# A four-layer graph network on one core: the first quad weighed ahead of additions, and three row stages that divide, scale or turn ahead of taking results

### What is the reference?

```python
x = layernorm(x + L0(x)); x = layernorm(x + L1(x)); x = layernorm(x + L2(x)); x = layernorm(x + L3(x))
# L1: attention with 8 heads over edges
k, q, v = x @ Wk.T + bk, x @ Wq.T + bq, x @ Wv.T + bv
att = ((q[dst] + edge_weight * rel_att) * k[src]).sum(-1) / sqrt(dk)
e = exp(att - segment_max(att, dst)[dst]); w = e / segment_sum(e, dst)[dst]
h = relu(segment_sum(w * (v @ rel_msg)[src], dst))
# L3: 4 heads, then one head on the projected heads, then a gated recurrent unit
z = lrelu(h @ fc_W.T); e = lrelu((a_src[src] + a_dst[dst]) * pd * edge_w) * m_w   # softmax as above
x = lrelu(concat(heads)); x = lrelu(gat_layer(x, out_fc_W, ...))
r, zg = sigmoid(ir + hr), sigmoid(iz + hz); n = tanh(in_ + r * hn)
x = lrelu((1 - zg) * n + zg * h)
```

### What does the change do?

In `attend`, the wait for the exponentials and the weighing of the first quad move ahead of most of the late additions and of the fade; the block numbers of the late additions are loaded later in the quad form; in the wide form the scores move ahead of the last two early additions. In the first norm, scaling trails the sums by a group, turning runs ahead, and results are taken three steps later and in halves of a group. In the output projection `scores` trails `divide` by two groups, and in the gated unit `divide` runs one group earlier.

```diff
@@ attend, vector: fade_sums
                             ch.finish()
-                            dve.wait_ge(exps, m.n + 1)
@@ attend, vector: slot
-                            if l.there:
-                                late = blocks(mybir.EngineType.DVE, l.n * CH + LATE * UT, CH - LATE * UT)
-                                if by_quad:
-                                    weigh(l, 2)
+                            def late_blocks():
+                                return blocks(mybir.EngineType.DVE, l.n * CH + LATE * UT, CH - LATE * UT)
+                            if l.there and not by_quad:
+                                late = late_blocks()
+                            if l.there and by_quad:
+                                weigh(l, 2)
                             if m.there:
                                 scan_ends(m)
+                            if l.there and by_quad:
+                                late = late_blocks()
...
                             if c.there and by_quad:
                                 scores(c, 0)
+                            if l.there and wide:
+                                add_late(13)
+                            if m.there:
+                                dve.wait_ge(exps, m.n + 1)
+                                weigh(m, 0)
                             if l.there and by_quad:
                                 add_late(3)
                             if l.there and wide:
-                                add_late(13, 14, 15)
+                                add_late(14, 15)
                             if m.there:
                                 ks = blocks(mybir.EngineType.DVE, m.n * CH, LATE * UT)
                                 fade_sums(m, ks)
-                                weigh(m, 0)
...
                                     if wide:
-                                        add(5, 6, 7)
+                                        add(5)
+                            if c.there and wide:
+                                scores(c, 3)
+                            if m.there and wide:
+                                add(6, 7)
                             if c.there and by_quad:
                                 scores(c, 2)
-                            if c.there:
+                            if c.there and not wide:
                                 scores(c, 3)
@@ first norm (l1n), vector
-                            bs = gs[g]
-                            dve.wait_ge(mm, g + 1)
-                            dve.tensor_tensor(kvq[:, bs[0]:bs[-1] + 1, :], ps_o[:, 0:len(bs), 0:KQ],
+                            for k, bs in enumerate(halves(g)):
+                                dve.wait_ge(mm, half_of[g] + k + 1)
+                                dve.tensor_tensor(kvq[:, bs[0]:bs[-1] + 1, :], ps_o[:, 2 * k:2 * k + len(bs), 0:KQ],
...
+                        for k in range(N + 3):
+                            if k < N:
...
+                                norm_sums(dve, c, n, bs)
+                            if 0 <= k - 1 < N:
+                                norm_scale(dve, c, n, gs[k - 1], k - 1)
+                            if k == 1:
...
+                            if k >= 3:
+                                outputs(k - 3)
@@ first norm, scalar
+                        for k in range(N + 2):
+                            if k < N:
+                                norm_root(act, n, gs[k], k)
+                            if 0 <= k - 1 < N:
+                                norm_rows(act, n, gs[k - 1], k - 1)
+                            if k >= 2:
+                                copy(k - 2)
@@ first norm, tensor
+                        turn(1)
+                        for g in range(N):
                             pe.wait_ge(copied, g + 1)
-                            wait(pe, taken, g)
+                            for k, bs in enumerate(halves(g)):
+                                if g:
+                                    pe.wait_ge(taken, half_of[g - 1] + k + 1)
...
+                            if g + 2 < N:
+                                turn(g + 2)
@@ output projection (l3o), vector
-                        for g in range(N + 1):
+                        divide(0)
+                        for g in range(1, N + 2):
                             if g < N:
                                 divide(g)
-                            if g:
-                                scores(g - 1)
+                            if g >= 2:
+                                scores(g - 2)
@@ gated unit (gru), vector
+                        divide(0)
                         for k in range(N + 2):
-                            if k < N:
-                                divide(k)
+                            if k + 1 < N:
+                                divide(k + 1)
                             if 0 <= k - 1 < N:
                                 before_new(k - 1)
```

More of the change, by code:

```diff
@@ L1716, in gnn_program, with halves @@
                 gs = groups(4)
+                N = len(gs)
+                half_of = [2 * g for g in range(N)]
+                def halves(g):
+                    return [gs[g][k:k + 2] for k in range(0, len(gs[g]), 2)]
                 with phase() as block:
@@ L1724, in outputs @@
                         def outputs(g):
-                            bs = gs[g]
-                            dve.wait_ge(mm, g + 1)
-                            dve.tensor_tensor(kvq[:, bs[0]:bs[-1] + 1, :], ps_o[:, 0:len(bs), 0:KQ],
[L1728 to L1736, removed]
+                            for k, bs in enumerate(halves(g)):
+                                dve.wait_ge(mm, half_of[g] + k + 1)
+                                dve.tensor_tensor(kvq[:, bs[0]:bs[-1] + 1, :], ps_o[:, 2 * k:2 * k + len(bs), 0:KQ],
+                                                  b_all[:].unsqueeze(1).to_broadcast([P, len(bs), KQ]), ALU.add)\
+                                    .then_inc(taken, 1)
+                        for k in range(N + 3):
+                            if k < N:
+                                bs = gs[k]
+                                x = X[:, bs[0]:bs[-1] + 1, :].rearrange("p b d -> p (b d)")
+                                link(dve.scalar_tensor_tensor(x, acc[:, bs[0] * D:(bs[-1] + 1) * D], 0.0, x, ALU.max, ALU.add))
+                                norm_sums(dve, c, n, bs)
+                            if 0 <= k - 1 < N:
+                                norm_scale(dve, c, n, gs[k - 1], k - 1)
+                            if k == 1:
                                 dve.wait_ge(l1_in, 16 * (7 + H1))
@@ L1752, in _ @@
                                 dve.sem_inc(weights, 1)
-                            else:
-                                outputs(g - 1)
-                        outputs(len(gs) - 1)
+                            if k >= 3:
+                                outputs(k - 3)
                     @block.scalar
@@ L1761, in copy @@
                             act.wait_ge(turned, g + 1)
-                            wait(act, mm, g - 1)
+                            if g >= 2:
+                                act.wait_ge(mm, half_of[g - 1])
                             act.copy(flat(xt[:, g % 2, :, :], len(gs[g])), ps_x[:, g % 2, 0:k]).then_inc(copied, 1)
-                        for g, bs in enumerate(gs):
-                            norm_root(act, n, bs, g)
-                            if g:
-                                copy(g - 1)
-                            norm_rows(act, n, bs, g)
-                        copy(len(gs) - 1)
+                        for k in range(N + 2):
[5 more added lines that the diff above has]
+                                copy(k - 2)
                     @block.tensor
@@ L1785, in _ @@
                         pe.wait_ge(weights, 1)
-                        for g, bs in enumerate(gs):
-                            if g + 1 < len(gs):
-                                turn(g + 1)
+                        turn(1)
+                        for g in range(N):
                             pe.wait_ge(copied, g + 1)
-                            wait(pe, taken, g)
-                            for u in range(len(bs)):
-                                ins = pe.matmul(ps_o[:, u, 0:KQ], lhsT=xt[:, g % 2, u, :], rhs=w_all[:], start=True, stop=True)
-                            ins.then_inc(mm, 1)
+                            for k, bs in enumerate(halves(g)):
+                                if g:
+                                    pe.wait_ge(taken, half_of[g - 1] + k + 1)
+                                for u in range(2 * k, 2 * k + len(bs)):
+                                    ins = pe.matmul(ps_o[:, u, 0:KQ], lhsT=xt[:, g % 2, u, :], rhs=w_all[:], start=True, stop=True)
+                                ins.then_inc(mm, 1)
+                            if g + 2 < N:
+                                turn(g + 2)
                     @block.sync
@@ L1799, in _ @@
                             v = slice(bs[0], bs[-1] + 1)
-                            sp.wait_ge(taken, g + 1)
```

(1 more changed line is left out.)

### Where does the old version spend its time?

One profiled execution on the slowest core, in us unless ns is written; L12 is line 12 of the kernel. 1 busy time (PEld: TensorE's weight loads), 2 busy tenths in 40 slices (PEclk: granted clock), 3 DMA queues, 4 the chain that ended last, 5 costly groups with the idle time before them and its releaser, 6 DMA issues. The chain is left out here.

```text
span 3910.6 us, 57844 instructions
## 1 busy us (share of the span) xinstructions
PE 2510.9 (64%) x11073; PEld 1902.6 (49%) x11074; DVE 2288.4 (59%) x5939; ACT 1065.7 (27%) x2839; POOL 2114.1 (54%) x2382
## 2 busy tenths in 40 slices
PE   3355554456666638888859638888888545566554
PEld 2344444256656535655538425555555434445432
DVE  5655555367777754444439676666666545555433
ACT  0344444200000015444420434545454200000011
POOL 0577777076676606777750035555554047777600
PEclk9556566666666657787879768888888766655566
DMA  9566667266665613444427156666676034444500
GB/s 188 172 226 229 221 231 204 68 190 187 190 188 180 180 21 113 118 115 117 115 87 241 50 167 206 214 206 213 204 218 178 19 92 130 134 131 129 111 0 17
DMA packets 365511, 586.58 MB, mean 150 GB/s; under 512 B 111888, under 2 KB 197201, under 8 KB 361745
## 3 DMA queue, kind: packets, MB, share of 16 engines
q1 hardware_dynamic: 267809, 314.48, 26.6%
q0 software_dynamic: 93760, 250.83, 23.1%
q10 hardware_dynamic: 3872, 20.48, 1.6%
HBM read 438.05 MB, written 153.91 MB: 151 GB/s over the span
## 5 line engine op out<-in xcount | busy, mean ns | idle before, releaser
L1075 POOL DMA_INDIRECT l3e_gat<-t_z,l3e_idx x416 | 407.6, 980 | 295.3 <-PE l3e_ps_o L1154 173.0
L1154 PE MATMUL l3e_ps_o<-l3e_gat,l3e_hot 128*128 128x258 f32 x1664 | 506.2, 452 | 88.1 <-DVE l3e_gat L2382 73.1
L1075 POOL DMA_INDIRECT l1e_gat<-t_kv,l1e_idx x416 | 405.4, 975 | 180.1 <-issue 116.4
L1974 POOL DMA_INDIRECT t_msg<-l2m_msg,l2m_idx x416 | 408.6, 982 | 129.0 <-issue 81.2
L776 POOL DMA_INDIRECT l0e_gat<-t_hr,l0e_idx x416 | 413.5, 994 | 112.7 <-issue 92.7
L1075 POOL DMA_INDIRECT l3f_gat<-t_zo,l3f_idx x416 | 405.4, 975 | 123.7 <-issue 109.4
L1154 PEld LDWEIGHTS l3e_ps_o<-l3e_gat,l3e_hot 128*128 128x128 f32 x1664 | 348.2, 224 | 213.7 <-ACT l3e_gat L2388 99.4
L1267 DVE TENSOR_TENSOR work<-work,l3e_ps_o 128x516 f32 x416 | 287.1, 690 | 189.1 <-PE l3e_ps_o L1154 179.6
L2388 ACT ACTIVATE l3e_gat<-l3e_gat 128x128 f32<-128x128 f32 x1248 | 366.9, 389 | 0.0
L951 PE MATMUL l0e_ps_o<-l0e_gat,l0e_hot 128*128 128x128 f32 x832 | 189.6, 399 | 243.3 <-ACT l0e_gat L970 242.6
L951 PEld LDWEIGHTS l0e_ps_o<-l0e_gat,l0e_hot 128*128 128x128 f32 x832 | 161.9, 290 | 282.3 <-issue 224.3
(11 more groups left out here) (492 smaller groups left out, 4748.1 us busy)
## 6 DMA issues: line engine op xcount, KB each, us to landing
t_msg<-l0e_blank SPq DMA_DIRECT2D x26, 1056.0 KB, 4.7
t_hot<-l0e_hot SPq DMA_DIRECT2D x104, 256.0 KB
t_hot_t<-l0e_hot_t SPq DMA_DIRECT2D x104, 256.0 KB
l1e_hot_t<-t_hot_t SPq DMA_DIRECT2D x104, 256.0 KB, 3.2
l1e_hot<-t_hot SPq DMA_DIRECT2D x104, 256.0 KB, 2.8
l2m_hot_t<-t_hot_t SPq DMA_DIRECT2D x104, 256.0 KB
l3e_hot<-t_hot SPq DMA_DIRECT2D x104, 256.0 KB, 2.7
l3f_hot<-t_hot SPq DMA_DIRECT2D x104, 256.0 KB, 2.9
```

What stands on the lines that cost most here:

```text
L1075: pool.indirect_dma_start(out=gat[:, p, u, :], out_offset=None, in_=table, in_offset=bass.IndirectOffsetOnAxis(ap=idx[:, p, u:u + 1], axis ...
L1154: ins = pe.matmul(ps_o[:, b + k, 0:banks_w], lhsT=lhs, rhs=gat[:, m.r, u, k * banks_w:(k + 1) * banks_w], start=True, stop=True)
L1974: pool.indirect_dma_start(out=t_msg, out_offset=bass.IndirectOffsetOnAxis(ap=idx[:, q, u:u + 1], axis=0), in_=msg[:, q, u, :], in_offset=N ...
```

### What were the times without the change?

| | |
|---|---|
| median of 3 runs | 3910.51 us (3907.79 to 3918.66) |
| the profiled execution's own time | 3912.45 us |
| its span in the profile | 3910.6 us, 57844 instructions |
| PE / DVE / POOL / ACT busy | 64% / 59% / 54% / 27% |
| mean granted TensorE clock | 0.709 of full speed |

### What happened to the run time?

The kernel now needs 6.0% less time.

The changed kernel takes 3675.68 us (median of 4 runs, 3671.53 to 3676.57) against 3912.68 us for the kernel before on the same chip: a ratio of 0.9397, 95% interval 0.9382 to 0.9412. That is 237 us less; the forecast was 173 us less, and its range ended at 3690.

What follows compares the result with a forecast made beforehand. No single engine bounds the touched stages; each waits on a loop through three engines. 55 + 30 + 15 + 65 + 15 = 180 us off 3910.5, less a little for waits returning elsewhere, gave 3738 us, range 3690 to 3805.

Steps and rivals of the forecast that it cites:

- the shares taken of those waits: Row stages: 4.5 of 6.3 us over 12 steps, two thirds of the projection's wait, a third of the norm's.
- the right mechanism: Row stages: TensorE turns group g+1 before multiplying group g, so the multiply waits for VectorE's newest division.
- 55 us in the gated unit: Gated unit: 4.5 of TensorE's 6.3 us idle a step for the division goes, over 12 steps, about 55 us.
- 30 in the projection: Output projection: two thirds of VectorE's 46.2 us wait goes, 30 us.
- 15 in the norm: First norm: a third of VectorE's 41.0 us wait goes, 15 us, because its matmuls themselves are long.
- The limit that the forecast expected: Gated unit: with the division a group earlier, TensorE's own transposes and matmuls become the limit.
- The early weighing in the 4-head attention: Four-head attention: 2.5 of TensorE's 2.96 us wait for the first weighed quad goes in 26 chunks, 65 us.
- The scores moved ahead: Four-head attention: scores ahead of the last two additions bring little; TensorE's next transpose stands behind the spread matmuls.
- The 8-head pass: Eight-head attention: of 180.1 us GpSimd idle, 116.4 is plain issue; some 60 us can be won, 15 taken.
- The 1-head pass: One-head attention: 109.4 of 123.7 us are issue, the gathers set its pace, and it gains nothing.
- The way to a slower kernel: Early weigh, 0.65 us, delays late additions in 78 chunks; row stages, ScalarE-bound, gain nothing: 3960 us; slower 0.03.

### Why the forecast fell short: nearly all of the row stages' waits went

**Main cause.** The kernel became 237 us faster, and some 162 us of that come from the three row stages, whose loops through VectorE, TensorE and ScalarE left VectorE waiting 183.1 us for results; with preparation running further ahead it waits 20.1 us. With only the row stages changed the kernel took 3752.6 us, ratio 0.9597, and these stages had the same lengths as in the full change within 0.5 us. The rest is nearly all the 8-head attention's 20 us and the 4-head attention's 54 us.

**The step that failed: the shares taken of those waits.** The forecast named the right mechanism (TensorE turns the next group before it multiplies the present one, so the multiply waits for VectorE's newest division), and then took only a part of each wait, because TensorE's own work was to become the limit: 55 us in the gated unit, 30 in the projection, 15 in the norm, 100 in all. Measured: 85.0, 43.2 and 33.5. TensorE did not become the limit of any of the three. VectorE's busy time is 67.8 us of 97 in the gated unit, 60.6 of 71 in the projection and 31.4 of 47 in the norm, counting the filling and draining at the ends; TensorE's is 58.3, 42.7 and 26.1.

In the gated unit two things made up the difference. TensorE's wait of 6.3 us a step for the division was taken at 4.5, with no row behind the part left out, while the step fell by 85.0 / 12 = 7.1. It could fall by more than the wait because TensorE's work itself became faster: the granted clock in the middle of the stage rose from 0.63 to 0.94 of full speed once TensorE stood still for shorter times, that is from a mixture of 1.2 and 2.4 GHz to nearly always 2.4, and the input matmul's median went from 847 to 590 ns. With the old order and idle time filled by useless matmuls the clock rose to 0.98, and the stage lost 27 of its 183 us; so in the old order the clock alone can give back about a third of the 85 us, and most of them need the order. The Trainium skill, in "TensorE: Matmul & The Clock Gate", section "What's actually happening", says that TensorE's clock is throttled by default and that activity releases it; the clocks of 0.63, 0.94 and 0.98 agree. What the clock gives within the new order was not separated.

The limit that the forecast expected shows only where the clock falls: in two steps of the changed stage, at 0.74, TensorE works without a pause, VectorE waits 0.98 us for the gates, and the step takes 6.5 us; at 1.00 it takes 5.7 and VectorE waits for no other engine. With the new order and 2.7 us more of TensorE work a step the stage took 109.4 us instead of 97.7, TensorE busy without a break: at the full clock its own 4.0 us lie well below VectorE's 5.7, which is why no new limit appeared.

In the norm and the projection the same useless matmuls raised the clock from 0.71 and 0.69 to 0.83 and 0.87, and changed the stages by -3.3 and +2.2 us only. In the changed kernel the stages' own matmuls and transposes take 7.7 and 3.6 us less than before, against 33.5 and 43.2 us gained. So the order gave most of the norm's gain and nearly all of the projection's, and the shares of one third and two thirds were simply too low. That the norm's matmuls themselves are long was no reason for a small share: they still take 20.9 us (26.6 before), and VectorE waits only 8.3 us for them instead of 41.0. Whether the norm needs both its running ahead and its results in halves was not tried.

**The early weighing in the 4-head attention: a gain of the forecast's size, only half of it from the wait.** The forecast took 2.5 of TensorE's 2.96 us wait for the first weighed quad in each of 26 chunks, 65 us. With the scores put back in their old place, so that the weighing acts without them, this stage took 671.1 us against 748.6, 77.5 us less. TensorE's wait for the weighed quad, 73.1 us over the pass, is gone, but its wait for additions grew from 0.8 to 32.8 us. In all, TensorE stands idle 37 to 38 us less. The other 40 us are its work: the same matmuls took 574.5 us instead of 614.9, at a granted clock of 0.89 instead of 0.84. That the gain comes to 2.98 us a chunk, as much as the wait, is chance. Whether the shorter pauses raised the clock was not tried in this stage.

**The scores moved ahead: forecast as worth little, they cost 24 us.** That the next transpose stands behind the spread matmuls on TensorE held. What the forecast left out is the operation's other input: two additions earlier, the last gather has not landed. VectorE waited 49.3 us for gathers ahead of the scores, and 12.2 with the scores put back; the additions queued behind waited with it, and the stage took 694.7 instead of 671.1 us. Without this move the whole kernel took 3651.03 us, ratio 0.9343 against 0.9397. How the wait becomes 24 us is shown only in part. VectorE waited less for TensorE's sums in return, 81.9 us instead of 96.3, and TensorE's wait for additions is the same with and without the move, 33.8 and 32.8 us. Some 17 of the 24 us are TensorE's same matmuls, which take 591.2 us instead of 574.5 at a granted clock of 0.87 instead of 0.89: four chunks of 27.4 to 28.2 us at a clock of 0.81 to 0.82 occur with the scores moved ahead and not with them put back, while chunks at 0.93 take 24 to 25 us in both kernels. What made the clock fall in those four stays open.

The attention passes came out at 78 us for 80 by luck: 12.5 us too little was taken for the early weighing, 24 us went to the scores, and the other two passes gave 9 us more than forecast.

**The other attention passes.** The 8-head pass gained 19.7 us where 15 were taken. Which of its two changes gave them (the early weighing, or the block numbers loaded later) was not tried. TensorE's matmuls took 398.9 us there instead of 416.7, at a granted clock of 0.72 instead of 0.67, so part of the gain may be the clock's again. The 1-head pass, where GpSimd idles only 123.7 us, 108 of it plain issue, was forecast to gain nothing. It took 558.4 to 561.3 us in three kernels with the new order and 559.0 to 563.1 in three with the old, which overlap.

**The way to a slower kernel** that the forecast named, additions held up by the early weighing, left one trace: a wait of 1.30 us for an addition a chunk on TensorE, less than the 2.96 that it replaced.

### What carries over to other kernels?

Where engines hand groups round in a loop, take as the floor of what a stage will cost after the reordering the largest busy time of one engine, at the clock that shorter pauses will leave TensorE, and do not guess a share of the wait: here VectorE's 67.8, 60.6 and 31.4 us were the floor of 97.7, 70.9 and 47.6. The 30, 10 and 16 us above it include the filling and draining of the loop at its ends, so the floor alone would have promised too much. When a stage becomes shorter, compare TensorE's busy time as well as the waits: in the 4-head pass half of the early weighing's gain lay there. Before moving an operation forward in an in-order queue, look up when each of its inputs arrives, since all that stands behind it waits as well. Split a change that bundles several moves: one of these cost 24 us, hidden under the gain of its neighbour.

### What did the runs show of the hardware?

Matmuls that nothing reads made a stage faster: 96 of them, in the idle time of the gated unit's old order, took the granted clock of its middle from 0.63 to 0.98 and the stage from 182.7 to 155.4 us. The same means gave nothing in the output projection (116.3 us for 114.1). The granted clock rose there too, from 0.69 to 0.87 over the stage, but the stage's own matmuls and transposes took hardly less (45.7 us for 47.3), and VectorE's wait stayed, 48.5 us with the useless matmuls and 46.2 without. A higher mean clock need not reach the matmuls that count.
